# K stack built by loads and a copy inside SBUF, with a reordered SyncE queue and gated weight splits

**Profiler page.** The page is one execution under the profiler, slowest core; times in us unless marked ns, Lnnn a source line. Parts: engine busy times, 40 slices in busy tenths (PEclk is TensorE's granted clock), DMA queues, the critical chain, the costliest instruction groups (busy, mean ns, idle before and its releaser), DMA issues.

```text
span 341.0 us, 6235 instructions
## 1 busy us (share of the span) xinstructions
PE 240.4 (71%) x2150; PEld 188.7 (55%) x2150; DVE 204.9 (60%) x548; ACT 132.0 (39%) x326; POOL 129.1 (38%) x145
## 2 busy tenths in 40 slices
PE   0397172793986879768886398866529997889970
PEld 0385041772866677565774366644317875678740
DVE  4955364271672777827659678379844454355577
ACT  1275102353552527525344153663205444244310
POOL 8554000130460915609138532002064755744300
PEclk9999858597896979959779599989558999979995
DMA  7509989799195592865908740330013221320053
GB/s 157 162 33 215 160 168 179 130 275 156 39 236 87 146 201 63 204 102 148 207 17 189 109 144 1 119 106 12 1 46 80 77 68 57 83 75 23 6 185 101
DMA packets 41495, 38.93 MB, mean 114 GB/s; under 512 B 4795, under 2 KB 37575, under 8 KB 41464
## 3 DMA queue, kind: packets, MB, share of 16 engines
q1 hardware_dynamic: 39544, 34.27, 46.8%
q0 software_dynamic: 1920, 4.27, 4.5%
HBM read 29.50 MB, written 9.92 MB: 116 GB/s over the span
## 4 chain that ended last, share of the span: by engine, by line
PE 40%; DVE 23%; DMA 18%; SPq 7%; issue 5%; POOL 3%; ACT 2%; another core or an unknown queue 1%; POOLq 0%; ACTq 0%; DVEq 0%
PE bank L1232 10%; DMA qst<-mts 7%; PE bank L915 5%; DMA k_parts<-kp 5%; PE bank L944 4%; PE bank L1255 4%; PE bank L960 3%; DVE negm L1363 3%; SPq L466 3%; DMA x_all<-in_x_dram 2%; DMA kst<-k_parts 2%; PE bank L1259 2%; PE bank L968 2%; PE bank L933 2%; PE bank L1242 2%
## 5 line engine op out<-in xcount | busy, mean ns | idle before, releaser
L1363 DVE TENSOR_REDUCE negm<-bank 100x1 f32<-100x361 f32 x128 | 63.1, 527 | 62.3 <-PE bank L944 62.0
L755 ACT ACTIVATE probs<-bank 128x400 f32<-128x400 f32 x96 | 45.4, 502 | 43.4 <-PE bank L960 42.3
L633 POOL TENSOR_TENSOR kr<-kf,kp 128x361 f32<-128x361 f32 x16 | 13.7, 857 | 102.8 <-ACT kp L728 102.8
L944 PE MATMUL bank<-kst,qst 112*100 112x361 bf16 x128 | 40.9, 373 | 14.9 <-issue 7.7
L960 PE MATMUL bank<-qst,kst 115*128 115x100 bf16 x384 | 32.5, 220 | 21.7 <-DMA qst<-mts 21.6
L960 PEld LDWEIGHTS bank<-qst,kst 115*128 115x128 bf16 x384 | 24.6, 104 | 30.0 <-DMA qst<-mts 22.7
L1232 PE MATMUL bank<-w_experts,xTb 128*128 x120 | 33.8, 419 | 1.0 <-DVE xTb L1601 0.5
L915 PE MATMUL bank<-ct_part,wkv_part 128*128 128x362 f32 x96 | 27.6, 452 | 4.1 <-DVE wkv_part L1413 3.3
L677 POOL DMA_INDIRECT xg<-xn_rows,row_in x20 | 21.6, 1079 | 22.3 <-DVE row_in L1582 16.5
L683 POOL DMA_INDIRECT expert_rows<-yr,row_out x20 | 20.2, 1011 | 24.7 <-DVE yr L1609 21.3
L944 PEld LDWEIGHTS bank<-kst,qst 112*100 112x100 bf16 x128 | 16.5, 144 | 20.9 <-issue 9.9
(11 more groups left out here) (179 smaller groups left out, 459.6 us busy)
## 6 DMA issues: line engine op xcount, KB each, us to landing
kst<-k_parts SPq DMA_DIRECT2D x32, 270.8 KB, 6.5
w_experts_raw<-in_L_ffn_w_dram SPq DMA_DIRECT2D x24, 256.0 KB, 4.0
k_parts<-kp SPq DMA_DIRECT2D x16, 270.8 KB, 3.3
qst<-q_parts SPq DMA_DIRECT2D x14, 200.0 KB, 6.6
cx<-in_ctx_dram SPq DMA_DIRECT2D x8, 256.0 KB, 4.0
yb<-expert_rows SPq DMA_DIRECT2D x8, 200.0 KB
kst<-k_parts SPq DMA_DIRECT2D x16, 90.2 KB, 8.1
q_parts<-qp SPq DMA_DIRECT2D x4, 300.0 KB, 5.9
```

The costliest lines, as they stand in the source:

```text
L633: gp.tensor_tensor(kr[:, m, :], kf[:, m, :], kp[:, m, 0, :], ALU.subtract).then_inc(s_gp, 1)
L755: act.activation(probs[g % 2][:, c, :], s_bank[c][:, 0:GQ], ACT.Exp, scale=SCALE).then_inc(s_exp, 1)
L944: pe.matmul(bank[banks[h]][0:SQ, 0:SK], queries(b, 0, STACK, h), kst[b.odd][0:STACK, h, 0:SK], start=True, stop=True).then_inc(s_m_mm, 1)
L1363: ve.tensor_reduce(negm[:, h:h + 1, 0], bank[banks[h]][0:SQ, 0:SK], AX_X, ALU.max, negate=True).then_inc(s_m_rd, 1)
```

**Timings so far.**

| | us |
|---|---|
| median of 3 runs (lowest, highest) | 342.35 (341.91, 344.79) |
| profiled execution | 342.76 |
| its span | 341.0 |
| TensorE busy | 240.4 (71%) |
| VectorE busy | 204.9 (60%) |
| ScalarE busy | 132.0 (39%) |
| GpSimd busy | 129.1 (38%) |

**Computes.**

```python
Q = split_heads(x1 @ Wq + bq, SQ)          # x1 = layernorm(x); 8 x 16 heads x 100 x 16
K = split_heads(x2 @ Wk + bk, SK)          # x2 = ctx; 8 x 16 heads x 361 x 16
V = split_heads(x2 @ Wv + bv, SK)
scores = jnp.einsum('bhqd,bhkd->bhqk', Q, K) / jnp.sqrt(jnp.asarray(HEAD_DIM, Q.dtype))
attn = jax.nn.softmax(scores, axis=-1)
ctx = jnp.einsum('bhqk,bhkd->bhqd', attn, V)
...
x = x + ctx @ Wo + bo                      # then layernorm, router over 8 experts, top 2,
x = x + shared_out + out_experts           # y = (silu(x @ w1) * (x @ w3)) @ w2 for each expert
```

**Change tried.** The seven products use K parts 0, 1, 2, 0, 1, 2, 0. They are reordered to 0, 1, 2, 0, 0, 1, 2, with Q's parts to match. Loads bring in the first four (parts 0 to 2, and part 0 again); a transfer inside SBUF, `repeat_k`, copies the first 48 rows of the stack to the last 48, padding columns too. It is issued from SyncE after a wait for the loads of that half. In the loop, `load_weights` goes ahead of `store_k`. On GpSimd `cut_weights` handles its two pieces one after the other, each behind a wait for one half of the shift chain of a batch; the last norm steps (`rstd_of`) go between the last splits.

```diff
--- before.py
+++ after.py
@@ -24,7 +24,7 @@
 
 
 PARTS = 3
-RUNS = [(0, 3), (1, 3), (2, 1)]
+RUNS = [(0, 3), (2, 1), (1, 3)]
 
 PASSES = [(0, 0), (1, 0), (0, 1)]
 FIRST = 16512
@@ -82,6 +82,8 @@
     G = H // HG
     GQ = HG * SQ
     STACK = sum(k for _, k in RUNS) * HD
+    FIRST_RUN = RUNS[0][1] * HD
+    AGAIN = STACK - FIRST_RUN
     ROWS = STACK + PARTS
     ONES = STACK // 32 * 32
     NT = B * SQ
@@ -332,7 +334,8 @@
         s_v_ev = sem("v_evacuated")
         s_kp = sem("k_parts_ready")
         d_k = [sem(f"k_parts_stored_m{m}") for m in range(KC)]
-        d_kst = [[sem(f"k_stack{i}_in_m{m}") for m in range(KC)] for i in range(2)]
+        d_kparts = [[sem(f"k_parts{i}_in_m{m}") for m in range(KC)] for i in range(2)]
+        d_kst = [[sem(f"k_stack{i}_repeated_m{m}") for m in range(KC)] for i in range(2)]
         s_bv = sem("bv_spread")
         s_bias_mm = sem("bv_times_wo_done")
         s_bias = sem("output_bias_ready")
@@ -461,12 +464,18 @@
 
                     sp.wait_ge(s_s_mm, TC * (G * (b.n - 2) + G // KC * (m + 1)))
                     sp.sem_inc(s_apart, 1)
-                first = 0
-                for _, parts in RUNS:
-                    sp.dma_start(kst[b.odd][first:first + parts * HD, m * HM:(m + 1) * HM, 0:SK],
+                heads = slice(m * HM, (m + 1) * HM)
+                for first, parts in ((0, PARTS), (FIRST_RUN, 1)):
+                    sp.dma_start(kst[b.odd][first:first + parts * HD, heads, 0:SK],
                                  k_dram[b.odd][m][:, :, 0:parts, :].rearrange("h d k t -> (d k) h t")
-                                 ).then_inc(d_kst[b.odd][m], 16)
-                    first += parts * HD
+                                 ).then_inc(d_kparts[b.odd][m], 16)
+
+            def repeat_k(b, m):
+
+                sp.wait_ge(d_kparts[b.odd][m], 32 * (b.pair + 1))
+                heads = slice(m * HM, (m + 1) * HM)
+                sp.dma_start(kst[b.odd][AGAIN:STACK, heads, :], kst[b.odd][0:FIRST_RUN, heads, :]
+                             ).then_inc(d_kst[b.odd][m], 16)
 
             def store_q(half, m):
                 cols = slice(half * HALF, (half + 1) * HALF)
@@ -530,12 +539,16 @@
             store_q(0, 1)
             stack_k(at(0), 0)
             stack_q_parts(0)
+            repeat_k(at(0), 0)
             stack_k(at(0), 1)
             load_ctx(at(2))
             store_k(at(1), 0)
+            repeat_k(at(0), 1)
             store_k(at(1), 1)
             stack_k(at(1), 0)
             stack_k(at(1), 1)
+            repeat_k(at(1), 0)
+            repeat_k(at(1), 1)
             for m in range(KC):
                 store_q(1, m)
 
@@ -548,12 +561,15 @@
                 load_shift(i, 1)
                 if i.n == 0:
                     stack_q_parts(1)
-                store_k(i.plus(2), 0)
+                else:
+                    repeat_k(i.plus(1), 1)
                 if i.n + 3 < B:
                     load_ctx(i.plus(3))
+                load_weights(weights)
+                store_k(i.plus(2), 0)
                 store_k(i.plus(2), 1)
-                load_weights(weights)
                 stack_k(i.plus(2), 0)
+                repeat_k(i.plus(2), 0)
                 load_shift(i.plus(1), 0)
                 stack_k(i.plus(2), 1)
 
@@ -561,6 +577,7 @@
             for n, e in enumerate((E, 0, 1, 2, 3, 4)):
                 iteration(at(n), e)
             load_shift(at(B - 2), 1)
+            repeat_k(at(B - 1), 1)
             load_weights(5)
             store_rows(LN2[0])
             store_rows(LN2[1])
@@ -640,15 +657,14 @@
 
             cuts = [0]
 
-            def cut_weights(e):
+            def cut_weights(e, shifts=0):
 
                 gp.wait_ge(d_w[e], 48)
-                cuts[0] += 1
-                for upper, _, raw in weight_parts(e):
-                    ins = gp.tensor_copy(upper, raw)
-                ins.then_inc(s_w_hi, 1)
-                gp.wait_ge(s_w_hi, cuts[0])
-                for upper, lower, raw in weight_parts(e):
+                for n, (upper, lower, raw) in enumerate(weight_parts(e)):
+                    wait_count(gp, s_mp, shifts + n if shifts else 0)
+                    cuts[0] += 1
+                    gp.tensor_copy(upper, raw).then_inc(s_w_hi, 1)
+                    gp.wait_ge(s_w_hi, cuts[0])
                     ins = gp.tensor_tensor(lower, raw, upper.bitcast(F32), ALU.subtract)
                 ins.then_inc(s_w, 1)
 
@@ -656,21 +672,22 @@
             split_k(at(1))
             split_k(at(2))
             split_k(at(3))
-            cut_weights(E)
+            cut_weights(E, KC * 2 + 1)
             split_k(at(4))
-            cut_weights(0)
+            cut_weights(0, KC * 3 + 1)
             split_k(at(5))
             rstd_of(3, LN2[0])
-            cut_weights(1)
+            cut_weights(1, KC * 4 + 1)
             split_k(at(6))
-            cut_weights(2)
+            cut_weights(2, KC * 5 + 1)
             split_k(at(7))
             rstd_of(4, LN2[1])
-            cut_weights(3)
-            cut_weights(4)
+            cut_weights(3, KC * 6 + 1)
+            cut_weights(4, KC * 7 + 1)
+            rstd_of(5, LN2[2])
             cut_weights(5)
-            for n in range(2, 5):
-                rstd_of(n + 3, LN2[n])
+            rstd_of(6, LN2[3])
+            rstd_of(7, LN2[4])
 
             def gather(r):
                 wait_count(gp, s_tx, r - XG + 1)
@@ -1036,7 +1053,7 @@
             pe.wait_ge(s_qf, 2 * KC)
             pe.wait_ge(d_qst[0], 16 * STACK // HD)
             for m in range(KC):
-                pe.wait_ge(d_kst[0][m], 16 * len(RUNS))
+                pe.wait_ge(d_kst[0][m], 16)
                 for h in range(m * HM, (m + 1) * HM):
                     max_scores(at(0), h, first_max_banks)
                     if h == HM:
@@ -1095,7 +1112,7 @@
                         if maxima and h % HM == 0:
 
                             m = h // HM
-                            pe.wait_ge(d_kst[i.plus(1).odd][m], 16 * len(RUNS) * (i.plus(1).pair + 1))
+                            pe.wait_ge(d_kst[i.plus(1).odd][m], 16 * (i.plus(1).pair + 1))
                             if i.n + 1 == HB:
                                 pe.wait_ge(d_qst[1], 16 * STACK // HD)
                         if maxima and max_banks[h] not in max_banks[:h] and max_banks[h] == 7:
```

**Estimate beforehand.** Between batches TensorE's waits for the shift's transfer (21.6 us) and the shift chain (7.6 us) were taken as the most to win, 29 us; 342.35 - 8 (shift) - 4 (splits) + 1 (late norm) = about 331.5 us, range 324 to 339.

**Effect.** Slower: a run takes 3.3% more time than it did.

The changed kernel takes 352.31 us (median of 10 runs, 349.96 to 356.68) against 341.29 us before (10 runs, 337.87 to 344.79): a ratio of 1.0334, 95% interval 1.0281 to 1.0387. It is slower by 11 us, where 11 us less had been forecast. The profiled execution has a span of 347.1 us.

The account below looks back on a forecast made before the run.

Parts of the forecast that it names:

- The failed step: SyncE, ahead of the shift: waiting for loaded copies to land takes an estimated 4 us, about 2.5 us of it new.
- fewer packets: K loads per half batch: 384 fewer packets on 16 engines save 1.5 us per half.
- the forecast 2 us earlier: Shift's landing between batches: net 1.5 + 3.1 - 2.5 = 2 us earlier in each of four iterations, 8 us.
- 65 ns of an engine each: Transfer queue: price of one packet in engine time, from 0.468 x 16 x 341.0 us / 39,544.
- its 7.83 us: Kernel before, between batches: the next batch's shift, queued behind K's copies, took this long from issue to landing.
- The weights ahead of the store of K: Transfer queue: 768 rows, 3.1 us, leave before the store of K, no longer between it and the shift.
- The gated splits: GpSimd weight split behind the shift chains: returns some 4 of the 7.6 us TensorE waited for the chain.
- The late norm: Near the end: later GpSimd work ahead of this norm costs about 1 us.
- The path to the other side: SyncE's two waits per batch each hold the shift 4 us; six batches about 1.5 us longer, 350 us; slower 0.07.

**Why the prediction was wrong.**

**The main cause is the repeat inside SBUF.** With the rest of the change kept and all seven copies loaded, the kernel took 330.45 us, 0.9745 of before; with the repeat the same kernel is at 352.31 us, 1.0334 of before. The repeat is the transfer that copies the first 48 rows of the K stack to its last 48, issued from SyncE behind a wait for the loaded copies. The difference, 0.059 of 340 us, is 20 us. The traces put it at 3.6 us in each of four middle batches (21.0 against 17.4 us), 3.1 us in the first, and 1.3 us ahead of it: 18.8 us, against 18.2 us between the two spans. The other parts of the change made up for some of this, and the kernel came out 11 us slower than before.

**The failed step: the wait on SyncE was counted once per batch, and only for what it does to the shift.** The prediction took the wait for loaded copies as 2.5 us ahead of the shift, and set it against 1.5 us for fewer packets and 3.1 us for the weights. The chain of waits of the changed kernel between two batches' scores has the wait twice, at 4.84 and 4.46 us:

```profile
110.15 4.84 DMA kst<-k_parts
...
115.00 0.56 SPq L477
...
120.01 4.29 DMA k_parts<-kp
...
124.81 4.46 DMA kst<-k_parts
...
129.29 0.56 SPq L477
...
129.89 2.83 DMA qst<-mts
...
132.77 1.18 PE bank L977 x12
```

From the issue of the copies to the landed shift it is 132.7 - 124.4 = 8.3 us. Without the repeat, the chain of the same piece reads:

```profile
128.03 4.54 DMA k_parts<-kp
...
132.72 0.33 SPq L466
...
134.12 5.45 DMA qst<-mts
...
139.61 0.70 PE bank L960 x12
```

which is 139.6 - 132.7 = 6.9 us. The shift lands sooner once issued, 2.83 instead of 5.45 us, but it is issued 4 us later. From the issue of the copies to the first scores, five batches took 8.3 to 8.7 us with the repeat and 6.7 to 7.8 us without it; in the kernel before, four took 7.5 to 9.5 us, so the shift did not land the forecast 2 us earlier. The wait ahead of the shift costs a net 1.4 us per batch, where the prediction had 2.5 - 1.5 = 1.0 us: this part was only a little too small. It is less than half of the 3.6 us per batch.

The wait that was not counted stands at a second place: it keeps context, weights and then the next store of K from being issued. In the batch shown the store left as soon as SyncE was free, at 120.01 us; GpSimd had its data ready at 119.78 us, so there the two paths were about even. Two batches later SyncE was the later one by about 1 us, and in the other two of the four it waited for the data. Without the repeat SyncE had time to spare; it had issued the weights by 123.70 us and waited until 128.03 us for the data:

```profile
122.28 1.42 SPq L504 DMA_DIRECT2D w_experts_raw<-in_L_ffn_w_dram  x3
128.03 2.76 SPq L454 DMA_DIRECT2D k_parts<-kp  x2
```

How the remaining 2.2 us per batch divide between this wait, the repeat's own trip and the clock is not shown. No run issued the repeat from another engine, which would keep the trip and free SyncE.

**A term was missing: the repeat's own trip.** The prediction followed the shift alone. But the maxima of the next batch stand right behind the first scores in TensorE's order and need the K stack. It now makes two trips one after the other, 4.7 us for the last of the loaded copies and 3.9 us for the repeat. Before, the last of three loads landed 8.1 us after issue; without the repeat but with the weights moved it landed after 6.5 us. So the two trips in series are hardly longer than the one in the fuller queue of before, and 2 us longer than the one that the rest of the change would have allowed. With the shift issued ahead of the repeat, TensorE's wait for the shift fell from 33.5 to 10.6 us and the one for the repeat rose from 16.1 to 26.7 us; the time stayed at 347.05 us, 1.0267 of before. So it matters little which of the two transfers is held; the other then holds TensorE. The Trainium skill, "DMA: Bandwidth & Descriptors", section "Anatomy of one DMA — SWDGE (gpsimd) path", says that any wait for a semaphore happens on the issuing sequencer, ahead of dispatch. The trace agrees: SyncE issues nothing between 110.73 + 0.75 and 115.00 us. The same section says of transfers issued from GpSimd that most of their fixed time is spent until the last byte is confirmed as landed; these here are issued from SyncE, and no run splits their time.

**The clock was lower too.** TensorE was granted 0.86 of full speed over the four middle batches with the repeat and 0.95 without; of its two levels, 1.2 and 2.4 GHz, the twelve first scores run at the lower one (1.18 us) in four of five batches with the repeat and at the higher one (0.70 us) in four of five without, where TensorE had waited less ahead of them. Its busy time for the same instructions is 66.97 against 62.38 us, at most 1.2 us of the 3.6 us per batch. The prediction had no term for the clock.

**Packets: the count was right, its use wrong.** 5,376 packets fewer were moved, the 384 per half that the prediction had less the 48 long ones, for 16 halves. The prediction turned each one into time, at 65 ns of an engine each, as if the queue were full. Yet over the middle batches the share of the transfer engines is 0.65 before the change, 0.60 with the repeat and 0.91 without it: with the repeat it was not their work that set the pace. Before the change they did work throughout in the first iteration (1.04 in the windows view, against 0.78 with the repeat), and from there the prediction took its 7.83 us.

**The weights ahead of the store of K: right.** With them put back, the changed kernel took 358.84 us, 1.0604 of before, so they are worth 9 us; the kernel before with the gated splits alone is at 1.0135, and with the weights moved as well, and both stores of K behind the load of context, at 0.9745, 13 us less. The prediction gave this 3.1 us in each of four batches, 12 us. In the first iteration they cost some 2 us.

**The gated splits: the wait went, but no time was won.** The gates hold each piece of a weight split until a half of the shift chain is done. TensorE's wait for the shift chain fell from 7.6 to 0.4 us, more than the 4 us forecast, but with the gates alone the wait for the shift's transfer grew from 21.6 to 34.3 us. The late norm (that of batches 4 and 5, ahead of the shared expert), priced at 1 us, lengthened its stage by 5 us (21.7 against 16.7 us), as its two VectorE instructions ran beside the last weight splits and took 3.52 instead of 0.73 us. Before the change the pair ahead of it, for batches 2 and 3, took 3.71 us beside a split, and it takes 1.02 us now; the two batches in which it runs are 5.1 us shorter. The collision was moved, not added. With the last two splits ungated the stage was back at 16.9 us, though the total, 1.0396 of before, showed no gain. The gates alone made the kernel 1.35% slower. The Trainium skill, "SBUF — State Buffer", section "SBUF: two separate sides", says that GpSimd and certain VectorE instructions take turns at a shared port pair for whole instructions. By that rule an instruction beside a split waits for its end. The trace agrees: the pair takes 3.52 us against 0.72 us alone, and it ends at 219.64 us, just behind GpSimd's subtraction, at 219.49 us.

**The path to the other side** named the right place: SyncE, held back by its two waits per batch, for a time of 350 us, to which it gave 7 in 100. That this lies near the measured 352.31 us is in part luck. Its 1.5 us per batch does not follow from its terms (two waits of 4 us less 1.5 and 3.1 us would be 3.4 us), and the middle batches did not get longer than before, 21.0 against 21.2 us. Against before, the profiled execution lost its time ahead of the first scores (2.3 us), in the first iteration (5.0 us) and in the late norm's stage (4.9 us).

**What to carry to other kernels.**

A transfer that reads what another has just landed adds a landing time of its own, here 3.9 us, to whatever waits for the data. The shorter first trip gave back only part of it, 4.7 instead of 6.5 us. The wait also stops all that its issuing engine has behind it. Fewer packets pay only where the transfer engines set the pace; look at their share in the stage and at the waits, and count trips in series first. When a change has several parts, run it with each part out: here two parts together made the kernel 2.5% faster, and a third hid that and 3% more.

**What the runs showed of the hardware that had not been expected.**

A 288 KB copy inside SBUF in 48 long rows landed 3.9 us after issue, hardly sooner than a 270.8 KB load in 384 short rows with its 90.2 KB companion, 4.2 and 4.7 us: here most of the time did not depend on the number of packets. What else was queued mattered more, as before the change the same two loads took 6.5 and 8.1 us. A two-instruction normalisation of 100 x 512 numbers on VectorE took 0.73 us alone and 3.52 us beside GpSimd's splits. And the gates, which cleared a 7.6 us wait, were worth nothing by themselves (1.0135 of before); with the weights ahead of the store as well the kernel turned faster. The weights without the gates were not run, so what the gates add to them is open.
